# Cross-attention softmax rows of two tiles: transposed on TensorE, or by VectorE blocks and a round trip through DRAM

### Which function is being tuned?

```python
# x: (4, 512, 512)  ctx: (4, 512, 256)  W_mem: (512, 256)  W_gate: (512, 1024)
memory_proj = einsum('bme,de->bmd', ctx, W_mem)
scores = einsum('bnd,bmd->bnm', x, memory_proj) / sqrt(512)
attn = softmax(scores, axis=-1)
memory_context = einsum('bnm,bmd->bnd', attn, memory_proj)
gate_input = concatenate([x, memory_context], axis=-1)
gate = sigmoid(einsum('bnf,df->bnd', gate_input, W_gate) + b_gate)
fused = x + gate * memory_context
out = fused * rsqrt(mean(fused**2, axis=-1) + 1e-6) * norm_w
```

### What does the change do?

In batches 1 to 3, VectorE transposes the rows of tiles 0 and 1 in blocks of 32x32 (`flip`), into `flipped`. Four DMAs store `flipped` to a DRAM tensor, one for each group of 32 partitions and 128 KB each, and when all four have landed one DMA of 512 KB loads it as `moved`, in which the blocks lie where the transposed tiles have them. ScalarE and VectorE make the high and low parts from `moved` rather than from PSUM, after those of tiles 2 and 3. The eight transposes of tiles 0 and 1 are gone from TensorE. In all batches VectorE normalises tiles 0 and 1 ahead of the row maxima of tiles 2 and 3, and the loop of SyncE is unrolled. The core of the diff:

```diff
@@ -52,6 +52,8 @@
 
     TILES = [(n, slice(0, D)) for n in range(TN)]
     LAST_PIECES = TILES[:-1] + [(TN - 1, slice(0, D // 2)), (TN - 1, slice(D // 2, D))]
+    Q, QN = 32, P // 32
+    MOVED = 2
     POOL_FUSED = 3
     DVE_FUSED = TN - POOL_FUSED
 
@@ -94,6 +96,8 @@
         ct_hi, ct_lo = hi_lo("ct", [P, KE, N])
 
         prob = sb("prob", [P, TN, M])
+        flipped = sb("flipped", [P, QN, MOVED, KM, Q])
+        moved = sb("moved", [P, QN, MOVED, KM, Q])
         neg_max = sb("neg_max", [P, TN])
         row_sum = sb("row_sum", [P, TN])
         inv_sum = sb("inv_sum", [P, TN])
@@ -107,6 +111,8 @@
         ident = sb("ident", [P, P])
         warm = sb("warm", [P, 512], BF16)
 
+
+        blocks = nc.dram_tensor("blocks", [QN, Q, QN, MOVED * KM * Q], F32, kind="Internal").ap()
 
         gate = [stack.enter_context(nc.psum_tensor(f"gate{n}", [P, D], F32)) for n in range(TN)]
         work = [stack.enter_context(nc.psum_tensor(f"work{n}", [P, 512], F32)) for n in range(4)]
@@ -182,6 +191,9 @@
         WARM_UP = 8
         WM_LOADS = [slice(0, 1), slice(1, 2), slice(2, 4)]
 
+        def in_tile_order(whole, t):
+            return whole[:, :, t * P:(t + 1) * P].rearrange("p s (q i) -> p q s i", i=Q)
+
         block = stack.enter_context(nc.Block())
 
         @block.sync
@@ -206,11 +218,21 @@
             sp.dma_start(normw[:, :], norm_w.partition_broadcast(P)).then_inc(normw_loaded, 16)
 
             def store_rows(b):
-                for i, (n, cols) in enumerate(pieces(b)):
+                for i, (n, cols) in enumerate(pieces(b) if b == B - 1 else TILES):
                     sp.wait_ge(rows_done, TN * b + i + 1)
                     sp.dma_start(out[b, n * P:(n + 1) * P, cols], rows[:, n, cols]).then_inc(stored[i], 16)
 
-            with sp.Fori(0, B - 1) as b:
+            def move_blocks(b):
+                sp.wait_ge(flip_done, MOVED * b)
+                for q in range(QN):
+                    sp.dma_start(blocks[:, :, q, :].rearrange("c j r -> j c r"),
+                                 flipped[q * Q:(q + 1) * Q, :, :, :, :].rearrange("j c t s i -> j c (t s i)"))\
+                        .then_inc(blocks_stored, 16)
+                sp.wait_ge(blocks_stored, 16 * QN * b)
+                sp.dma_start(moved[:, :, :, :, :].rearrange("p q t s i -> p (q t s i)"),
+                             blocks.rearrange("c j q r -> (c j) (q r)")).then_inc(moved_loaded, 16)
+
+            for b in range(B - 1):
 
                 sp.wait_ge(xt_ready, KD * (b + 1))
                 sp.dma_start(xt_raw[:, :, :], x_t[b + 1]).then_inc(xt_loaded, 16)
@@ -218,11 +240,14 @@
                 sp.dma_start(ctxt_raw[:, :, :], ctx_t[b + 1]).then_inc(ctxt_loaded, 16)
                 sp.wait_ge(ctx_ready, KM * (b + 1))
                 sp.dma_start(ctx_raw[:, :, :], ctx[b + 1]).then_inc(ctx_loaded, 16)
+                if b > 0:
+                    move_blocks(b)
                 store_rows(b)
                 for i in range(TN):
                     sp.wait_ge(stored[i], 16 * (b + 1))
                 sp.dma_start(rows[:, :, :], x[b + 1].rearrange("(t p) d -> p t d", p=P))\
                     .then_inc(x_loaded, 16)
+            move_blocks(B - 1)
             store_rows(B - 1)
             for i in range(TN):
                 sp.wait_ge(stored[i], 16 * B)
@@ -355,11 +380,16 @@
                         act.wait_ge(wgt_loaded[2 + n // 2], 16)
                         nc.scalar.activation(wg2_hi[:, n, :], wgt_raw[:, KD + n, :], ACT.Copy)\
                             .then_inc(wg2_hi_done, 1)
-                for n in range(TN):
-                    act.wait_ge(pt_done, TN * b + n + 1)
+                for n in range(0 if first else MOVED, TN):
+                    act.wait_ge(pt_done, n + 1 if first else MOVED * b + n + 1)
                     nc.scalar.activation(pt_hi[:, :, n * P:(n + 1) * P],
                                          tile_bank[n][:, :].rearrange("p (m j) -> p m j", j=P), ACT.Copy)\
                         .then_inc(pt_hi_done, 1)
+                if not first:
+                    act.wait_ge(moved_loaded, 16 * b)
+                    for t in range(MOVED):
+                        nc.scalar.activation(in_tile_order(pt_hi, t), moved[:, :, t, :, :], ACT.Copy)\
+                            .then_inc(pt_hi_done, 1)
                 if first:
                     act.wait_ge(wmt_loaded, 16)
                     for e in range(KE):
@@ -521,8 +551,6 @@
                     scores(b, n, first)
                 if not first:
                     gate_x(b, 1, first)
-                    transposes(b, 0)
-                    transposes(b, 1)
                     gate_x(b, 2, first)
                 else:
                     gate_x(b, 2, first)
@@ -592,6 +620,12 @@
                 nc.vector.tensor_scalar(prob[:, n, :], prob[:, n, :], inv_sum[:, n:n + 1], None, ALU.mult)\
                     .then_inc(prob_ready, 1)
 
+            def flip(b, t):
+                dve.wait_ge(prob_ready, TN * b + t + 1)
+                nc.vector.transpose(flipped[:, :, t, :, :].rearrange("p c s i -> p s c i"),
+                                    prob[:, t, :].rearrange("p (s c j) -> p s c j", s=KM, c=QN))\
+                    .then_inc(flip_done, 1)
+
             def gate_sum(b, n):
                 dve.wait_ge(gate_done, TN * b + n + 1)
                 nc.vector.tensor_tensor(z[:, n % 2, :], gate[n][:, :], bias[:, :], ALU.add).then_inc(z_done, 1)
@@ -627,15 +661,26 @@
                                                    in1=xw_hi[:, e, :].bitcast(F32), op0=ALU.mult,
                                                    op1=ALU.subtract).then_inc(xw_ready, 1)
                 row_max(b, 0)
-                for n in range(1, TN):
-                    row_max(b, n)
-                    normalise(b, n - 1)
-                normalise(b, TN - 1)
-                for n in range(TN):
-                    dve.wait_ge(pt_hi_done, TN * b + n + 1)
+                row_max(b, 1)
+                normalise(b, 0)
+                if not first:
+                    flip(b, 0)
+                normalise(b, 1)
+                if not first:
+                    flip(b, 1)
+                row_max(b, 2)
+                row_max(b, 3)
+                normalise(b, 2)
+                normalise(b, 3)
+                for i, n in enumerate(range(TN) if first else range(MOVED, TN)):
+                    dve.wait_ge(pt_hi_done, TN * b + i + 1)
                     ns = slice(n * P, (n + 1) * P)
                     remainder(pt_lo[:, :, ns], tile_bank[n][:, :].rearrange("p (m j) -> p m j", j=P),
                               pt_hi[:, :, ns], pt_ready)
+                if not first:
+                    for t in range(MOVED):
+                        dve.wait_ge(pt_hi_done, TN * b + TN - MOVED + t + 1)
+                        remainder(in_tile_order(pt_lo, t), moved[:, :, t, :, :], in_tile_order(pt_hi, t), pt_ready)
                 if first:
                     for e in range(KE):
                         dve.wait_ge(wmt_hi_done, e + 1)
```

More of the change, by code:

```diff
@@ L155, in bass_gated_cross_attention @@
         prob_ready = sem("prob_ready")
+        flip_done = sem("flip_done")
+        blocks_stored = sem("blocks_stored")
+        moved_loaded = sem("moved_loaded")
         pt_done = sem("pt_done")
```

### What did one profiled run look like?

One profiled execution on the slowest core, in us unless ns is written; L12 is line 12 of the kernel. 1 busy time (PEld: TensorE's weight loads), 2 busy tenths in 40 slices (PEclk: granted clock), 3 DMA queues, 4 the chain that ended last, 5 costly groups with the idle time before them and its releaser, 6 DMA issues.

```text
span 180.4 us, 2303 instructions
## 1 busy us (share of the span) xinstructions
PE 169.7 (94%) x774; PEld 138.5 (77%) x774; DVE 90.3 (50%) x154; ACT 77.6 (43%) x161; POOL 74.0 (41%) x85
## 2 busy tenths in 40 slices
PE   7689998999999999999999999999999999999950
PEld 2458887888888888888888888888888888888840
DVE  0564499225468275402667285212676384213683
ACT  2568378730354144463452154463554062212550
POOL 1005078993286000198694000298693000000682
PEclk9999999999999999999999999999999999999997
DMA  4999960300004396000004594000015420000014
GB/s 135 259 394 413 390 273 0 116 0 0 0 5 172 89 385 285 0 4 0 0 0 174 148 423 184 0 0 0 0 39 191 161 78 0 0 0 0 2 58 174
DMA packets 8167, 20.54 MB, mean 114 GB/s; under 512 B 736, under 2 KB 1248, under 8 KB 7776
## 3 DMA queue, kind: packets, MB, share of 16 engines
q1 hardware_dynamic: 8160, 20.45, 30.8%
HBM read 16.25 MB, written 4.19 MB: 113 GB/s over the span
## 4 chain that ended last, share of the span: by engine, by line
PE 85%; DVE 5%; DMA 4%; SPq 2%; issue 1%; ACT 1%; POOL 1%; POOLq 0%; DVEq 0%
PE work L401 16%; PE work L402 16%; PE work L400 16%; PE gate L400 12%; PE gate L402 12%; PE gate L401 12%; DMA wgt_raw<-w_gate_t_dram 4%; PE work L467 3%; DVE prob L592 3%; DVE neg_max L585 1%; SPq L191 1%; SPq L194 1%; POOL mean_eps L273 1%; DVE wg_lo L571 0%; ACT wg_hi L308 0%
## 5 line engine op out<-in xcount | busy, mean ns | idle before, releaser
L260 POOL TENSOR_TENSOR rows<-v,rows 128x512 f32<-128x512 f32 x12 | 15.5, 1293 | 41.3 <-DVE v L604 41.2
L242 POOL TENSOR_TENSOR ctxt_lo<-ctxt_raw,ctxt_hi 128x512 fp32r<-128x512 f32 x8 | 10.7, 1354 | 50.9 <-ACT ctxt_hi L324 37.6
L400 PE MATMUL gate<-wg_hi,xt_hi 128*128 128x512 f32 x64 | 25.7, 402 | 0.1
L402 PE MATMUL gate<-wg_hi,xt_lo 128*128 128x512 f32 x64 | 25.0, 391 | 0.0
L401 PE MATMUL gate<-wg_lo,xt_hi 128*128 128x512 f32 x64 | 24.9, 390 | 0.0
L333 ACT ACTIVATE z<-z 128x512 f32<-128x512 f32 x16 | 10.1, 632 | 26.7 <-DVE z L597 26.7
L352 ACT ACTIVATE prob<-work,neg_max 128x512 f32<-128x512 f32 x16 | 11.0, 688 | 22.4 <-DVE neg_max L585 22.2
L571 DVE TENSOR_TENSOR ct_lo<-work,ct_hi 128x512 fp32r<-128x512 f32 x8 | 5.5, 692 | 25.3 <-ACT ct_hi L372 25.3
L585 DVE TENSOR_REDUCE neg_max<-work 128x1 f32<-128x512 f32 x16 | 11.0, 690 | 13.2 <-PE work L402 12.8
L571 DVE TENSOR_TENSOR pt_lo<-work,pt_hi 128x512 fp32r<-128x512 f32 x16 | 10.2, 683 | 11.7 <-ACT pt_hi L360 11.7
L604 DVE SCALAR_TENSOR_TENSOR v<-z,work 128x512 f32<-128x512 f32 (+1 forms) x17 | 11.1, 656 | 8.8 <-ACT z L333 8.5
(11 more groups left out here) (81 smaller groups left out, 379.9 us busy)
## 6 DMA issues: line engine op xcount, KB each, us to landing
rows<-x_dram SPq DMA_DIRECT2D x4, 1024.0 KB, 5.5
out_dram<-rows SPq DMA_DIRECT2D x15, 256.0 KB, 2.1
xt_raw<-x_t_dram SPq DMA_DIRECT2D x3, 1024.0 KB, 7.1
wgt_raw<-w_gate_t_dram SPq DMA_DIRECT2D x4, 512.0 KB, 9.2
ctxt_raw<-ctx_t_dram SPq DMA_DIRECT2D x4, 512.0 KB, 8.4
ctx_raw<-ctx_dram SPq DMA_DIRECT2D x4, 512.0 KB, 8.5
xt_raw<-x_t_dram SPq DMA_DIRECT2D x4, 256.0 KB, 4.6
wmt_raw<-w_mem_t_dram SPq DMA_DIRECT2D x1, 512.0 KB, 11.0
```

The lines of the kernel that those rows point to most:

```text
L242: nc.gpsimd.tensor_tensor(lo, raw, hi.bitcast(F32), ALU.subtract).then_inc(ready, slices)
L260: nc.gpsimd.tensor_tensor(rows[:, n, cols], v[:, n % 2, cols], rows[:, n, cols], ALU.add)\
L400: nc.tensor.matmul(bank, w_hi, m_hi, start=start, stop=False)
L402: return nc.tensor.matmul(bank, w_lo, m_hi, start=False, stop=stop)
```

### How long did it take before?

| | us |
|---|---|
| time, median of 3 runs (lowest, highest) | 183.05 (181.83, 183.96) |
| span of the profiled execution | 180.4 |
| TensorE busy | 169.7 (94%) |
| VectorE busy | 90.3 (50%) |
| ScalarE busy | 77.6 (43%) |
| GpSimd busy | 74.0 (41%) |
| one DMA issue on SyncE's queue, loads of batch 2 | 0.33 to 0.69 |
| loads still moving in batch 2, from 108 to 110 us | 410 GB/s |
| loads still moving in batch 2, from 112 to 116 us | 0 GB/s |

### What was expected?

The prediction took TensorE to bound the kernel: about 2 us of waiting in each of three batches, 6 us, against 2.65 us of transposes saved, makes it 3.3 us slower, 186.3 us, with a range of 183.0 to 190.5.

### What happened to the run time?

Slower: a run takes 0.99% more time than it did.

The kernel with the change takes 184.31 us (median of 20 runs, 183.48 to 185.67); the kernel before, run beside it, takes 182.73 us (20 runs, 181.52 to 183.97). The ratio is 1.0099, with a 95% interval of 1.0076 to 1.0122: slower by about 1%. The span of the profiled execution is 182.0 us against 180.4.

The account below looks back on a forecast made before the run.

Parts of the forecast that it names:

- TensorE bounds the kernel: In batches 1 to 3 TensorE runs matmul after matmul without waiting; time removed, or a wait put before it, counts in full.
- 0.88 us a batch: Removing eight TensorE transposes, with the slower matmul after them, saves 0.88 us in batch 2, 2.65 us over three batches.
- a block transpose takes about 0.7 us and four issues about 1.6: VectorE's two block transposes, about 0.7 us each, end near 108.3 us; SyncE's four issues, about 0.4 each, at 109.9.
- the load of 512 KB lands 4.2 us after its issue: Load of the moved blocks from DRAM: half of a 1 MB load's data, so about 4.2 us, landing at about 116.2.
- the forecast's steps: Batch 2 chain: block transposes to 108.3 us, issues to 109.9, stores to 111.7, load to 116.2, last passes to about 118.0.
- the next batch's loads may push the stores back: In batches 1 and 2 those loads move until about 110.4 us and may delay the stores' landing near 111.7; no size given.
- some tenths for the semaphores: Added after the copies and last subtraction end at about 118.0 us in batch 2: some tenths of a microsecond.
- 2 us a batch: TensorE, free for attend_ctx at 116.45 us in batch 2, stands about 2 us ahead of it in each of three batches.
- 6 us of late starts: TensorE's waits ahead of attend_ctx in batches 1 to 3, about 2 us each, 6 us together.
- 3.3 us slower: Whole kernel: 6 us of waits against 2.65 us of transposes saved; slower by over 1% had chance 0.70.
- ScalarE and VectorE have room for the rest: The change's other work on these two engines fits in their free time; no cost was put in the sum.
- the softmax's new order costs batch 0 a few tenths at most: Reordering the softmax in batch 0 costs a few tenths of a microsecond at most.

### Why was the prediction right in direction and too large in size?

The main cause: the softmax rows of tiles 0 and 1 come back from DRAM after TensorE has run out of other work. In each of batches 1 to 3 the matmuls that use them begin late by 1.76, 1.64 and 0.78 us (restart included), 4.18 us in all, against 2.65 us of transposes saved, and these batches took 1.65 us longer. A second, smaller cost stands in batch 0: it took 0.62 us longer from its first row maximum on, 44.08 us against 43.46, and the chain of waits there runs over the softmax's new order. In the traced execution that first row maximum came 0.67 us earlier than in the kernel before, so the span grew by 1.6 us, from 180.4 to 182.0. With everything of the change left in but nobody waiting for the round trip, the kernel took 181.04 us against 182.22 of the kernel before (ratio 0.9916).

- That TensorE bounds the kernel, so that time taken off it counts in full, and a wait put before it too: right. The transposes are worth what was forecast, 0.88 us a batch: with no wait for the round trip a batch was 0.58 us shorter than in the kernel before, 0.88 less the 0.3 us that the last passes on ScalarE and VectorE still asked. Where the wait for the round trip is longer than they are, they are worth nothing: with the eight transposes run again on TensorE, unread, batches 1 and 2 took 0.3 us less than in the changed kernel and batch 3, with its shorter wait, 0.44 us more; the kernel took 184.55 us, a ratio of 1.0105 to the kernel before, where the changed kernel has 1.0099.
- That a block transpose takes about 0.7 us and four issues about 1.6: right within 0.4 us, with 0.71 us each and 1.78 to 1.96 us for the four issues. The Trainium skill ("VectorE: DVE Perf Modes", The three transpose paths) states that VectorE transposes blocks of 32x32 only, not a whole 128x128; this kernel's 0.71 us of VectorE work are of that kind, and the detour of 7.75 us from the last of them to the landed load puts the blocks in place.
- That the load of 512 KB lands 4.2 us after its issue: this is the term that was mis-sized. It took 3.2 us in all three batches. The forecast took 2.6 us of the 5.5 us of a 1 MB load as data, at 410 GB/s, and held the other 2.9 for fixed. In batch 3, where no other load moves, this made most of the difference: with the forecast's steps (block transposes, issues, stores, load, last passes) moved from batch 2 to that batch's start the stores would land at 153.2 us and the load at 157.7; the load was issued at 153.3, and its first reader began at 156.55. From the stores' landing to the load's the forecast's sum holds 4.5 us, 0.3 more than the 4.2 it names, and 3.2 were measured. The Trainium skill ("DMA: Bandwidth & Descriptors", Anatomy of one DMA) gives for transfers issued from GpSimd a fit of about 2.0 us plus the bytes at 436 GB/s; an estimate by that page is 3.2 us for 512 KB, and the 3.2 us of this trace, on SyncE's queue, agree; for 1 MB the estimate is 4.4 us, where this trace has 5.4.
- That the next batch's loads may push the stores back: named, but left out of the sum. The stores landed 3.2 and 2.9 us after their issue in batches 1 and 2 and 2.3 us in batch 3. Counted as the forecast did, from the end of the fourth issue to the last landing, that is 2.7, 2.5 and 1.8 us, where the forecast had 1.8 in all batches: right in batch 3, too short in the other two. With the x_t loads of batches 2 and 3 cut to 64 KB, the load followed 3.6 us after the first store in every batch and not 4.6 and 4.5, and the kernel took 182.7 us, a ratio of 1.0017; by the traces that is 1.7 us, as much as batches 1 to 3 had grown. In batches 1 and 2 this cancelled the load that was taken too long, which was luck: moved to the later start of batch 2 in the changed kernel, the forecast's steps end at 118.8 us and the measured ones at 118.74.
- That some tenths for the semaphores make it 2 us a batch: too much. The forecast's own steps ended 1.55 us after TensorE would be free, and the measured ones in batch 2 stand 0.02 to 0.04 us apart. So 6 us of late starts were forecast and 4.18 came, and 3.3 us slower became 1.5 in batches 1 to 3.
- That ScalarE and VectorE have room for the rest: right in batches 1 to 3, as the run in which nobody waited carried all the rest and was faster than the kernel before. Its 0.3 us of residual wait are the one place there where the passes of the two engines show.
- That the softmax's new order costs batch 0 a few tenths at most: too little, and it was left out of the sum. In all five traces with the change batch 0 was 0.61 to 0.64 us longer than in the kernel before: ScalarE's copies of gate weights came later, GpSimd's work behind them too, and TensorE waited 0.32 to 0.34 us for it. That this is the order's doing is read from the chain of waits; no run took the order out alone.

With tile 0 alone sent through DRAM, the one traced execution had no wait ahead of these matmuls and batches 0.41 us shorter than before, but the median was 182.18 us, a ratio of 1.0006 (0.9966 to 1.0047). By that trace batches 1 to 3 won 1.18 us and batch 0 lost 0.62, and the 0.56 us left would be a ratio of 0.997: the interval holds that, but no gain is shown. In batch 1 the blocks landed about 0.2 us before their first reader; whether they came late in other executions is open.

### What carries over to other kernels?

Taking work off the engine that bounds a kernel pays only if its replacement is through before that engine needs it: write down the two times, not the two costs. For a detour through DRAM, sum the issues, the store, the load and the passes behind it, and look at what is already in the same queue: with half the bytes and a start 1.3 us earlier, the load was issued only 0.5 and 0.8 us earlier where the next batch's loads lay ahead, and 1.85 us where none did. Here the detour took 7.75 us and the passes behind it 2 us, where TensorE had 8.3 us of other matmuls (109.00 to 117.26 us in batch 2). Where a bounding engine waits, work put back is free up to the length of the wait, and work taken out of it buys nothing: the eight transposes put back unread cost nothing in batches 1 and 2, which waited about 1.4 us, and 0.44 us in batch 3, which waited 0.5. And an order changed on an engine that is busy half of the time can still hold up what stands behind it on other engines: batch 0 grew by 0.62 us, and the chain of waits there starts at the row maxima that were moved back.

### What was not expected of the hardware?

The stores' landing depended on what lay ahead of them by 0.9 us (2.3 us in batch 3, 3.2 in batch 1), and this reached the end of batches 1 and 2: with the loads ahead cut to 64 KB these took 0.92 and 0.91 us less. A start of `attend_ctx` after a wait cost 0.11 us beside the wait itself, as its first matmul took 0.50 us and not 0.39. TensorE's granted clock stayed at 1.00, its level of 2.4 GHz, from 63.53 to 144.97 us, a stretch that holds both waits of about 1.5 us.
